# One norm by ScalarE instead of two in a row before the second attention, and the router's comparisons on VectorE

## What was changed

Where the entry of the second attention had two norms in a row (statistics, root and apply by VectorE, GpSimd, VectorE, and all of it again on the result), it has one set of statistics; the factor is `(var*(1+eps) + eps*eps)` to the power of -1/2, which is what two norms in a row give. The apply is done by ScalarE with scale and bias, for which GpSimd makes `neg` and `off`. The closing steps after it are one round earlier. In the router, GpSimd's eight `tensor_scalar` of 128x16 (compare and multiply in one) become two VectorE comparisons of 128x64 and two GpSimd multiplications of 128x64. The semaphores of keys and values are merged.

```diff
         def by_act(p, g):
-            return p in (1, 2, 3) or (p == 0 and g > 0)
+            return p in (1, 2, 3, 4) or (p == 0 and g > 0)
...
         def norm_rstd(pool, p, g):
...
+            if p == 4:
+
+                nc.gpsimd.tensor_scalar(m.ve[:, :], m.mv[:, :, 1], 1.0 + EPS, EPS * EPS, ALU.mult, ALU.add)\
+                    .then_inc(m.sem["var"], 1)
+            else:
+                nc.gpsimd.tensor_scalar(m.ve[:, :], m.mv[:, :, 1], EPS, None, ALU.add).then_inc(m.sem["var"], 1)
             if by_act(p, g):
                 nc.gpsimd.tensor_scalar(m.neg[:, :], m.mv[:, :, 0], -1.0, None, ALU.mult).then_inc(m.sem["var"], 1)
...
             nc.gpsimd.tensor_tensor(m.rs[:, :], m.ve[:, :], NHALF[:, :], ALU.pow).then_inc(m.sem["rstd"], 1)
             if by_act(p, g):
                 pool.wait_ge(m.sem["rstd"], r + 1)
                 nc.gpsimd.tensor_tensor(m.off[:, :], m.neg[:, :], m.rs[:, :], ALU.mult).then_inc(m.sem["off"], 1)
...
         def norm_scale(a, p, g):
...
             for i in range(TG):
                 nc.scalar.activation(m.xn[:, i:i + 1, :], X[:, ds(g * TG + i, 1), :], ACT.Identity,
                                      bias=m.off[:, i:i + 1], scale=m.rs[:, i:i + 1]).then_inc(m.sem["xn"], 1)
...
         def route_index(v, s, g):
...
             nc.vector.tensor_copy(IF[:, :, :], I8[:, :, 0:2]).then_inc(s["ifl"], 1)
+            v.wait_ge(s["ifl"], g + 1)
+            for r in range(2):
+                nc.vector.tensor_tensor(SA[:, r, :, :], IOTA[:, :].rearrange("p (t e) -> p t e", t=1)
+                                        .broadcast_to([P, TG, E1]), IF[:, :, r:r + 1].broadcast_to([P, TG, E1]),
+                                        ALU.is_equal).then_inc(s["sa"], 1)
...
         def route_scores(pool, s, g):
...
             carry_pool()
+            pool.wait_ge(s["sa"], 2 * g + 2)
             for r in range(2):
-                for i in range(TG):
-                    last = nc.gpsimd.tensor_scalar(SA[:, r, i, :], IOTA[:, :], IF[:, i, r:r + 1],
-                                                   W12[:, r, i:i + 1], ALU.is_equal, ALU.mult)
-            last.then_inc(s["sa"], 1)
-            pool.wait_ge(s["sa"], g + 1)
-            nc.gpsimd.tensor_tensor(SC[:, :, :], SA[:, 0, :, :], SA[:, 1, :, :], ALU.add).then_inc(s["sc"], 1)
-            pool.wait_ge(s["sc"], g + 1)
+                nc.gpsimd.tensor_tensor(SB[:, r, :, :], SA[:, r, :, :], W12[:, r, :].rearrange("p (t o) -> p t o", o=1)
+                                        .broadcast_to([P, TG, E1]), ALU.mult).then_inc(s["sc"], 1)
+            pool.wait_ge(s["sc"], 3 * g + 2)
+            nc.gpsimd.tensor_tensor(SC[:, :, :], SB[:, 0, :, :], SB[:, 1, :, :], ALU.add).then_inc(s["sc"], 1)
+            pool.wait_ge(s["sc"], 3 * g + 3)
...
-        CM = dict(evac=5, turn=6, add=6, stats=6, apply=7, apply2=8, tr=9, hi=9, lo=9, k=10, v=11)
+        CM = dict(evac=5, turn=6, add=6, stats=6, apply=7, tr=8, hi=8, lo=8, k=9, v=10)
...
         def moe_act(a, s, r, half, span, kv):
...
+            gi = moe_closing(r, span, "apply")
+            if gi is not None:
+                norm_scale(a, 4, gi)
...
         def moe_pool(pool, s, r, half, span):
...
-            for rnd, what in enumerate(("stats", "apply")):
-                gi = moe_closing(r, span, what)
-                if gi is not None:
-                    norm_rstd(pool, 4, gi, rnd)
+            gi = moe_closing(r, span, "stats")
+            if gi is not None:
+                norm_rstd(pool, 4, gi)
...
         def moe_dve(v, s, r, half, span, kv):
...
-            gi = moe_closing(r, span, "apply")
-            if gi is not None:
-                norm_apply(v, 4, gi)
-                norm_xn_wait(v, 4, gi)
-                carry_v()
-                norm_stats(v, 4, gi, 1)
-            gi = moe_closing(r, span, "apply2")
-            if gi is not None:
-                norm_apply(v, 4, gi, 1)
```

More of the change, by code:

```diff
@@ L127, in __init__ @@
                 self.xn = sb(f"XN{tag}", [P, TG, C])
[L128 to L131, removed]
+                self.neg = sb(f"NM{tag}", [P, TG])
+                self.off = sb(f"NO{tag}", [P, TG])
+                self.sem = sems(f"norm_{tag}", "stats agg var rstd off xn xp xthi xt" + " aff" * (tag == "m"))
         chains = {t: Chain(t) for t in "fam"}
@@ L184, in program @@
         SA = sb("SA", [P, 2, TG, E1], F32, moe)
+        SB = sb("SB", [P, 2, TG, E1], F32, moe)
         SC = sb("SC", [P, TG, E1], F32, moe)
@@ L239, in nf @@
             return {0: 0, 1: NG, 2: 0, 3: 2 * NG, 4: 0, 5: NG}[p] + g
-        def nf_round(p, g, rnd):
-            return nf(p, g) if p < 4 else (2 * g + rnd if p == 4 else 2 * NG + g)
         def normed(eng, p, g):
@@ L257, in by_act, with var_count, norm_stats, norm_rstd @@
         def by_act(p, g):
-            return p in (1, 2, 3) or (p == 0 and g > 0)
+            return p in (1, 2, 3, 4) or (p == 0 and g > 0)
         def nf_act(p, g):
[L263 to L271, removed]
+            return g if p in (2, 4) else nf(p, g) - 1
+        def var_count(p, g):
+            return 2 * (nf(p, g) + 1) - (p in (0, 1, 3)) - (p == 5)
+        def norm_stats(v, p, g):
+            r, m = nf(p, g), chain(p)
             for i in range(TG):
-                src = chain(p).xn[:, i:i + 1, :] if rnd else X[:, ds(g * TG + i, 1), :]
-                nc.vector.bn_stats(chain(p).bst[:, i, :], src).then_inc(chain(p).sem["stats"], 1)
-            v.wait_ge(chain(p).sem["stats"], (r + 1) * TG)
+                nc.vector.bn_stats(m.bst[:, i, :], X[:, ds(g * TG + i, 1), :]).then_inc(m.sem["stats"], 1)
+            v.wait_ge(m.sem["stats"], (r + 1) * TG)
             if r:
-                v.wait_ge(chain(p).sem["rstd"], r)
+                v.wait_ge(m.sem["rstd"], r)
             carry_v()
             for i in range(TG):
-                nc.vector.bn_aggr(chain(p).mv[:, i, :], chain(p).bst[:, i, :]).then_inc(chain(p).sem["agg"], 1)
-        def norm_rstd(pool, p, g, rnd=0):
-            r, m = nf_round(p, g, rnd), chain(p)
+                nc.vector.bn_aggr(m.mv[:, i, :], m.bst[:, i, :]).then_inc(m.sem["agg"], 1)
+        def norm_rstd(pool, p, g):
+            r, m = nf(p, g), chain(p)
             pool.wait_ge(m.sem["agg"], (r + 1) * TG)
@@ L288, in norm_rstd @@
             carry_pool()
-            nc.gpsimd.tensor_scalar(m.ve[:, :], m.mv[:, :, 1], EPS, None, ALU.add).then_inc(m.sem["var"], 1)
+            if p == 4:
[3 more added lines that the diff above has]
+                nc.gpsimd.tensor_scalar(m.ve[:, :], m.mv[:, :, 1], EPS, None, ALU.add).then_inc(m.sem["var"], 1)
             if by_act(p, g):
                 nc.gpsimd.tensor_scalar(m.neg[:, :], m.mv[:, :, 0], -1.0, None, ALU.mult).then_inc(m.sem["var"], 1)
-            pool.wait_ge(m.sem["var"], var_count(p, g, rnd))
+            pool.wait_ge(m.sem["var"], var_count(p, g))
             nc.gpsimd.tensor_tensor(m.rs[:, :], m.ve[:, :], NHALF[:, :], ALU.pow).then_inc(m.sem["rstd"], 1)
@@ L306, in norm_scale, with norm_apply, norm_xn_wait @@
                                      bias=m.off[:, i:i + 1], scale=m.rs[:, i:i + 1]).then_inc(m.sem["xn"], 1)
[L308 to L313, removed]
-            for i in range(TG):
[L315 to L320, removed]
+        def norm_apply(v, p, g):
+            r, m = nf(p, g), chain(p)
+            v.wait_ge(m.sem["rstd"], r + 1)
+            if r:
+                v.wait_ge(m.sem["xp"], r)
+            for i in range(TG):
+                nc.vector.tensor_scalar(m.xn[:, i:i + 1, :], X[:, ds(g * TG + i, 1), :], m.mv[:, i, 0:1],
+                                        m.rs[:, i:i + 1], ALU.subtract, ALU.mult).then_inc(m.sem["xn"], 1)
+        def norm_xn_wait(v, p, g):
+            v.wait_ge(chain(p).sem["xn"], (nf(p, g) + 1) * TG)
         def norm_transpose(pe, p, g, bank):
-            norm_xn_wait(pe, p, g, 1 if p == 4 else 0)
+            norm_xn_wait(pe, p, g)
             if nf(p, g):
@@ L885, in route_index @@
                 v.wait_ge(s["th"], g)
-                v.wait_ge(s["sa"], g)
+                v.wait_ge(s["sc"], 3 * g)
             nc.vector.tensor_tensor(DL[:, :], T8[:, :, 0], T8[:, :, 1], ALU.subtract).then_inc(s["dl"], 1)
@@ L1040, in moe_pe @@
                 normed(pe, 4, gi)
-                claim_c(pe, kv["kfree"], gi + 1)
+                claim_c(pe, kv["free"], 2 * gi + 1)
                 split3(PS[:, C_BANK, :], [w[:, :, :].rearrange("p r d -> p (r d)") for w in WK1],
-                       xt(4, gi)).then_inc(kv["kp"], 1)
+                       xt(4, gi)).then_inc(kv["proj"], 1)
             gi = moe_closing(r, span, "v")
             if gi is not None:
-                claim_c(pe, kv["vfree"], gi + 1)
+                claim_c(pe, kv["free"], 2 * gi + 2)
                 for i in range(TG):
                     last = split3(PS[:, C_BANK, i * D1:(i + 1) * D1], xt_tile(4, gi, i), [w[:, :] for w in WV1])
-                last.then_inc(kv["vp"], 1)
+                last.then_inc(kv["proj"], 1)
```

(23 more changed lines are left out.)

## The program it belongs to

```python
x = L0_attn_x                                             # (2, 2048, 128)
x = x + 0.5 * _L0_ffn_ref(_layernorm(x, axis=-1), ...)    # dense FFN, 8 x 512
x = x + _L0_attn_ref(_layernorm(x, axis=-1), ...)
x = x + 0.5 * _L0_ffn_ref(_layernorm(x, axis=-1), ...)
x = x + 0.5 * _L1_ffn_ref(_layernorm(x, axis=-1), ...)    # MoE, 16 experts
x = x + _L1_attn_ref(_layernorm(x, axis=-1), ...)         # begins with a norm of its own
x = x + 0.5 * _L1_ffn_ref(_layernorm(x, axis=-1), ...)    # MoE again

# in _L1_attn_ref
def layer_norm(x, w, b, eps=1e-05):
    mu = jnp.mean(x, axis=-1, keepdims=True)
    var = jnp.var(x, axis=-1, keepdims=True)
    return (x - mu) * jax.lax.rsqrt(var + eps) * w + b
xn = layer_norm(x, norm_w, norm_b)
# in _L1_ffn_ref
logits = x @ router_weight
topk_w, topk_i = jax.lax.top_k(logits, K)                 # K = 2
topk_w = jax.nn.softmax(topk_w, axis=-1)
one_hot = (topk_i[..., None] == jnp.arange(E)[None, None, :]).astype(topk_w.dtype)
scores = jnp.einsum('tk,tke->te', topk_w, one_hot)
```

## The kernel as it stood

| | us |
|---|---|
| median of 3 runs | 1127.64 (1127.43 to 1127.76) |
| the profiled execution, its own time | 1126.87 |
| its span, slowest core (of 1119.5 to 1125.1) | 1125.1 |
| busy PE / DVE / ACT / POOL | 959.6 / 843.1 / 668.1 / 564.9 |

### One profiled run, no edit

One profiled execution on the slowest core, in us unless ns is written; L12 is line 12 of the kernel. 1 busy time (PEld: TensorE's weight loads), 2 busy tenths in 40 slices (PEclk: granted clock), 3 DMA queues, 4 the chain that ended last, 5 costly groups with the idle time before them and its releaser, 6 DMA issues. The chain is left out here.

```text
span 1125.1 us, 17284 instructions; the slowest of 8 cores (1119.5 to 1125.1 us)
## 1 busy us (share of the span) xinstructions
PE 959.6 (85%) x5806; PEld 416.6 (37%) x5806; DVE 843.1 (75%) x1483; ACT 668.1 (59%) x1138; POOL 564.9 (50%) x639
## 2 busy tenths in 40 slices
PE   5979898999899998998999998979785488888846
PEld 2434333333333343333333443434332145555522
DVE  4796678888888888888785457774488679899746
ACT  5856466666666666666667654545442177677813
POOL 4988433433443344343334566655443166567833
PEclk9999999999999999999999999989887699999967
DMA  8500100000010000000000000000000000000000
GB/s 217 142 1 1 29 1 2 17 13 1 1 29 1 1 9 20 1 2 1 1 1 1 1 1 1 1 1 1 1 0 1 1 1 1 1 1 2 2 0 10
DMA packets 20007, 14.58 MB, mean 13 GB/s; under 512 B 5040, under 2 KB 17232, under 8 KB 19920
## 3 DMA queue, kind: packets, MB, share of 16 engines
q1 hardware_dynamic: 19920, 13.48, 4.7%
HBM read 10.06 MB, written 0.26 MB: 9 GB/s over the span
## 5 line engine op out<-in xcount | busy, mean ns | idle before, releaser
L746 POOL TENSOR_TENSOR HL<-H,HH 128x512 f16<-128x512 f32 x256 | 300.9, 1178 | 367.5 <-ACT HH L716 365.1
L1599 DVE TENSOR_REDUCE MX<-PS 128x2 f32<-128x1024 f32 x128 | 155.9, 1218 | 13.2 <-PE PS L1581 13.2
L716 ACT CAST HH<-H 128x512 f16<-128x512 f32 x256 | 156.7, 612 | 14.7 <-DVE H L812 14.5
L1592 ACT ACTIVATE P<-PS 128x1024 f32<-128x1024 f32 x128 | 131.2, 1025 | 40.3 <-PE PS L1575 39.5
L709 ACT ACTIVATE SG<-PS 128x512 f32<-128x512 f32 x150 | 89.5, 597 | 109.1 <-PE PS L355 108.5
L804 DVE SCALAR_TENSOR_TENSOR SG<-SG,PS 128x512 f32<-128x512 f32 x150 | 102.8, 686 | 65.5 <-ACT SG L709 64.0
L1415 POOL TENSOR_TENSOR PL<-P,PH 128x512 f16<-128x512 f32 x96 | 116.9, 1236 | 58.4 <-ACT PH L1393 54.9
L812 DVE SCALAR_TENSOR_TENSOR H<-SG,PS 128x512 f32<-128x512 f32 x106 | 72.5, 684 | 91.7 <-PE PS L355 65.9
L706 ACT ACTIVATE SG<-PS 128x512 f32<-128x512 f32 x106 | 63.1, 595 | 85.5 <-PE PS L355 85.0
L816 DVE TENSOR_TENSOR H<-SG,PS 128x512 f32<-128x512 f32 x150 | 103.0, 687 | 5.2
L353 PE MATMUL PS<-XTH,WG 128*128 128x512 f16 x256 | 98.2, 384 | 9.0 <-issue 3.9
(11 more groups left out here) (252 smaller groups left out, 1929.7 us busy)
## 6 DMA issues: line engine op xcount, KB each, us to landing
WST<-in_L_ffn_Wg SPq DMA_DIRECT2D x8, 256.0 KB, 6.1
WST<-in_L_ffn_Wu SPq DMA_DIRECT2D x8, 256.0 KB, 5.9
WST<-in_L_ffn_Wd SPq DMA_DIRECT2D x8, 256.0 KB, 7.9
KR<-KQ SPq DMA_DIRECT2D x48, 32.0 KB, 1.9
QA<-KQ SPq DMA_DIRECT2D x48, 32.0 KB, 1.9
X<-in_L_attn_x SPq DMA_DIRECT2D x4, 256.0 KB, 7.7
RMD<-in_L_ffn_down_proj SPq DMA_DIRECT2D x1, 512.0 KB, 9.7
RWQ<-in_L_attn_Wq SPq DMA_DIRECT2D x1, 256.0 KB, 4.6
```

The lines of the kernel that those rows point to most:

```text
L716: nc.scalar.copy(HH[:, m % 4, :], H32[:, m % 4, :]).then_inc(s["hi"], 1)
L746: nc.gpsimd.tensor_tensor(HL[:, m % 4, :], H32[:, m % 4, :], HH[:, m % 4, :], ALU.subtract).then_inc(s["h"], 1)
L1592: nc.scalar.activation(P0[:, k % PRING, :, :], PS[:, S0_BANK:S0_BANK + 2, :], ACT.Exp, scale=float(D0) ** -0.5).then_inc(s["p32"], 1)
L1599: nc.vector.reduce_max(MX0[:, u % 2, i, 2 * pair:2 * pair + 2], PS[:, M0_BANK:M0_BANK + 2, :], AX.X)\
```

## Expected

TensorE was taken as the limit among the first MoE's rounds, with the closing and the second router's start exposed. Savings of 2.6 + 3.0 + 6.5 = 12 us gave 1115.5 us, between 1109 and 1121.5 us.

## Measured

The kernel now needs 1.5% less time.

The changed kernel took 1110.51 us (median of 4, 1109.99 to 1111.88) against 1127.7 us before: ratio 0.9849, 95% interval 0.9835 to 0.9864, so 17.2 us or 1.5% faster. One of the four executions of before took 1146.14 us in the chip's slower state, and it and the slow ones of the later runs are left out of the ratios.

The account below looks back on a forecast made before the run.

Parts of the forecast that it names:

- The second MoE's start: Router ahead of the second MoE's experts: GpSimd's eight operations, 3.23 us, become two of 0.32 us; 2.6 us saved, all on the path.
- The last group's closing: First MoE's end: the second norm's 4.18 us round goes, against ScalarE's slower apply and two GpSimd operations; keys some 3.0 us earlier.
- Among the expert rounds: First MoE's expert rounds: TensorE, the limit, gains only its waits; 5 of 9.2 us plus 1.5 us, 6.5 us saved.
- The way to the other side: First MoE's three inner groups: ScalarE, waiting for `off`, delays SiLU and `MHH`; 18 us lost, about 1133.5 us; slower: 0.02.

## Review

### Why the prediction was right in sign and short in size

**The main cause.** Of the 17.2 us, most came from the second of two norms in a row, taken off VectorE and out of its waits on GpSimd. With the one norm alone and the router left as it was, the kernel took 1115.0 us, 1.1% less than before; with the new router alone it took 1124.5 us, 0.3% less. In the part of the first MoE where the closing steps of three groups stand among the expert rounds, between the first group's end and the last group's, the time fell from 147.0 to 134.9 us (means of the eight cores, as all stretches here). Putting VectorE's operations back as idle work gave back 4.4 us of it, GpSimd's second root as idle work nothing more that could be seen (138.7 against 139.3 us), and the mutual waits of the two engines on top of that 6.2 us. That is all but 0.7 us of the 10.7 us by which the norm shortens this stretch once the router is new (145.6 to 134.9 us).

**The second MoE's start: right, a little short.** I took 2.6 us for GpSimd's eight operations of the router, 3.23 us, replaced by two. The scores came 2.9 us earlier, and the whole second MoE was 3.9 us shorter. What was missing is the clock: before, TensorE stood 2.77 us for the scores, and its next matmuls took 0.63 us at a granted clock of 0.50; after, it did not stand there and they took 0.38 us at 1.00. By the Trainium skill, "TensorE: Matmul & The Clock Gate", Part 1, the clock has two states, 1.2 and 2.4 GHz, and the throttled one is what an idle engine falls back to; the granted clock behind this wait agrees with that.

**The last group's closing: right.** It runs alone at the first MoE's end. I took 4.18 us off for the second round of statistics, root and apply, against ScalarE's slower apply and two small GpSimd operations, 3.0 us in all; measured 2.9 us, and it reached the attention whole. When VectorE applied the one norm instead, that closing was 1.1 us shorter still.

**Among the expert rounds: the step that was mis-sized.** I said that TensorE "is the limit there and gains no more than its waits", took 5 of the 9.2 us that TensorE stood for `UC` (VectorE's) and `MHL` (GpSimd's) between 740 and 850 us, added 1.5 us, and so had 6.5 us. Measured: 12.1 us between the first group's end and the last group's, less 2.0 us that were lost ahead of it, so 10.1 us. Two things were wrong. The window read was too short: over all of that part the waits were 12.0 us for `MHL` and 7.7 us for `UC` on the same core, 12.8 and 8.6 us on a core near the mean, and after the change 6.7 and 5.0 us. And TensorE gains more than its waits: its idle time fell by 7.7 us, from 32.7 to 25.0 us, and the same 539 matmuls took 109.9 us instead of 114.3 us, as the mean granted clock rose from 0.90 to 0.95. That the total still fell into the stated range owes something to luck: the 2.0 us lost ahead, which the prediction did not have either, offset part of the 5.6 us by which this term was short; without them the time would have been near 1108.5 us, below the 1109 us of its range.

**A cost that the prediction did not have.** The new router delays the dense FFN's rounds where TensorE is full. Its two comparisons take 0.38 us of VectorE ahead of the FFN's product `H` and the `UC` behind it, which before followed the index conversion at once, and the matmuls that wait for them start late. The wait for that `UC`, before and after:

```profile
683.66 0.39 PE L353 MATMUL PS<-XTH,MU 128*128 128x512 f16 x1 [0.21 <-DVE UC L1116]
```

```profile
688.08 0.39 PE L352 MATMUL PS<-XTH,MU 128*128 128x512 f16 x1 [0.58 <-DVE UC L1121]
```

With the router changed, alone or with the norm, the stretch from the first router to the first group's end was 69.0 us on the cores where nothing else happened, against 68.2 us: 0.8 us for two routers. The rest of the 2.0 us there is the clock (last section).

**The way to the other side did not open.** The prediction's rival was that ScalarE, waiting in order for GpSimd's offsets, holds back `SiLU` and the high halves by 6 us in each of three groups, 18 us in all. ScalarE does wait for the offsets, but 1.5 to 3.1 us a group, 7.6 us in all. The program works `SiLU` three rounds ahead of its use, and the kernel with VectorE's apply, in which ScalarE does not wait, was 3.5 us slower in that part.

**The sum.** By the eight cores' means: +0.3 us up to the first router, +2.0 to the first group's end, -12.1 to the last group's end, -2.9 in its closing, -0.1 and +0.4 up to and in the attention, -3.9 in the second MoE, together -16.3 us, where 12 us had been predicted.

### What to carry to other kernels

Where a closing step (here the norm behind a group's experts) stands among rounds that other engines pace, price it as the in-order time of the engine that also feeds the matmuls, plus its waits, and read TensorE's waits over the whole stretch that holds such steps, not over a sample. A stop of TensorE is paid twice when its clock falls after it, so look at the duration of the matmuls behind each wait and not only at the wait. Work that two engines hand to and fro can be worth giving to a third that has slack, even if it looks slower there: ScalarE's apply of a group took 1.65 us against VectorE's 1.12 us where each ran alone, but among the rounds it took 4.9 us for three groups against 8.5 us, and the kernel was 3.5 us faster there.

### What was not expected of the hardware

**VectorE and GpSimd slow each other.** Four `tensor_scalar` of 128x128 in float32, from SBUF to SBUF, took 1.11 us alone and 2.80 us beside GpSimd's subtractions for `MHL` (seen on the idle operations without and with the waits). In the kernel before the same is seen:

```profile
824.91 2.52 POOL L1096 TENSOR_TENSOR MHL<-MH,MHH 128x512 f16<-128x512 f32 x2
825.22 2.80 DVE L316 TENSOR_SCALAR XNm<-XNm,MVm,RSm 128x128 f32<-128x128 f32 x4
```

A single such operation took 0.34 us alone and up to 1.19 us. A `bn_stats` took 0.27 to 0.29 us with or without a subtraction beside it. In the changed kernel the product `MH32`, with both inputs in SBUF, took 0.70 us alone and 1.30 us on average where a subtraction ran beside most of it, while `GB` (0.68 us) and `UC` (0.73 to 0.75 us), with one input in PSUM, hardly changed. The subtraction itself took 1.15 to 1.16 us in the changed kernel's part among the rounds and up to 1.61 us before. The Trainium skill, "SBUF — State Buffer", section "SBUF: two separate sides", says that VectorE and GpSimd share a pair of ports that one instruction holds whole while the other blocks, and that only a VectorE operation in a two-port mode or with two SBUF inputs (these only against a GpSimd operation that reads SBUF) takes part. The durations of `MH32`, `GB`, `UC` and `bn_stats` agree with that; so do the 2.80 us if this `tensor_scalar` ran in a two-port mode, which no run here shows.

**The same stop cost the clock on some cores and not on others.** After VectorE's fill of `KB` (a memset of 1.76 us, ahead of the first group's end) TensorE stood 2.57 or 2.58 us in both kernels. Before, the matmuls behind it stayed at 0.38 us on six of eight cores and fell to 0.63 us for seven or eight matmuls on two, which took 69.9 us instead of 68.2 us for the stretch. After the change they fell on all eight (70.7 us, where 69.0 us would be the same without it). One of them, core 3 after, where the granted clock was 1.00 up to 694.0 us and 0.50 from 694.1 to 697.1 us:

```profile
693.48 0.39 PE L352 MATMUL PS<-XTH,MU 128*128 128x512 f16 x1 [2.57 <-DVE UC L1121]
693.70 0.38 PE L353 MATMUL PS<-XTL,MU 128*128 128x512 f16 x1
693.92 0.45 PE L354 MATMUL PS<-XTH,MU 128*128 128x512 f16 x1
694.16 0.63 PE L352 MATMUL PS<-MHH,MD 128*128 128x512 f16 x1
694.59 0.63 PE L353 MATMUL PS<-MHL,MD 128*128 128x512 f16 x1
```

It was seen in all kernels with the new router, on 6 to 8 of their cores, and on one core of the kernel with the norm alone. What decides it was not tried; a change elsewhere can shift it, by 1.7 us here.
